# Five batch tiles of 64, 128, 128, 128 and 64 rows in place of seven, the last one's first product begun inside the tile before it, and biases added in other places

### Which function is being tuned?

```python
V, D, F, L, B = 125000, 64, 26, 8, 512
IN_DIM = F * D                      # 1664
HIDDENS = (1024, 1024, 512)
pooled = emb_table[x].sum(axis=2)   # x: (512, 26, 8) random row numbers
feat = pooled.reshape(x.shape[0], -1)
for w1, b1, w2, b2 in layers:       # w1: (1664, h), w2: (h, 1664)
    h = relu(feat @ w1 + b1)
    feat = relu(h @ w2 + b2 + feat)
return sigmoid(feat @ lin_w + lin_b)
```

### Which lines change?

The batch is cut into five tiles. While the fourth tile (128 rows) goes through its second to sixth product, 1, 2, 2, 2 and 2 chunks of the last tile are turned and multiplied with w1 of the first layer into a PSUM bank of their own (`first_acc`); the last four follow when the fourth tile is done. There is a second, smaller `feat` buffer for this. The ring for gathered rows is 64 columns instead of 80 (48 instead of 64 in the last tile), and there are 7 slots for slabs instead of 6. In tiles of 128 rows biases are given to ScalarE's rectifying instructions, now one per chunk, where VectorE added those of the hidden layers and 13 instructions of ScalarE (line 442) added those of the feature layers to the residual. In tiles of 64 rows a matmul against a table of 24 bias rows starts each PSUM bank. VectorE adds the residual in place, and the hidden layers pass it by. All memory buffers and counters that follow from this are left out here.

```diff
-TILES = [128, 128, 64, 64, 64, 32, 32]
+TILES = [64, 128, 128, 128, 64]
 LAST = len(TILES) - 1
 FIRST_ROW = [sum(TILES[:t]) for t in range(len(TILES))]
-REDUCED = {(128, 128): [1, 1, 1, 1, 1, 1], (128, 64): [2, 2, 2, 2, 1, 1], (64, 64): [1, 1, 1, 1, 1, 0],
-           (64, 32): [2, 3, 2, 2, 2, 0], (32, 32): [1, 2, 1, 1, 1, 0]}
-REDUCED_AFTER = [REDUCED[pair] for pair in zip(TILES, TILES[1:])] + [[0] * 6]
-EARLY = [0] + [sum(r) for r in REDUCED_AFTER[:-1]]
+ASIDE = {(128, 64): [1, 2, 2, 2, 2]}
+REDUCED = {(64, 128): [0, 1, 1, 0], (128, 128): [0, 2, 2, 1], (128, 64): [1, 4, 4, 1]}
+REDUCED_IN = [REDUCED[pair] for pair in zip(TILES, TILES[1:])] + [[0] * 4]
+REDUCED_BEFORE = [0] + [sum(r) for r in REDUCED_IN[:-1]]
 BAG_UNITS = [4, 4, 4, 1]
-RING, LAST_RING = 80, 64
+RING, LAST_RING = 64, 48
 AREA = 16
 LOADED_FIRST = 2 * FPC * LOOKUPS
-SLOTS = 6
+SLOTS = 7
...
+    def aside_at(self, p):
+        counts = [] if self.last or not ALL[self.t + 1].aside else ASIDE[self.m, TILES[self.t + 1]]
+        if not p or not counts or not counts[p - 1]:
+            return {}, {}
+        done, count = sum(counts[:p - 1]), counts[p - 1]
+        begin, end = self.head(p), len(self.steps(p)) - 2
+        if p % 2 == 0:
+            units = [u for _, u in self.order_of(p)]
+            begin = self.steps(p).index((units.index(1), 0))
+        if self.turns_at(p) is not None:
+            end = min(end, self.turns_at(p))
+        turned = {begin + (end - begin) * i // count: done + i for i in range(count)}
+        multiplied = {begin + (end - begin) * (2 * i + 1) // (2 * count) + 1: done + i for i in range(count)}
+        return turned, multiplied
...
-            def add(unit, u, out, turned_ap, other):
-                dve.wait_ge(unit_turned, unit + 1)
-                if u >= 2:
-                    dve.wait_ge(unit_ready, unit - 1)
-                nc.vector.tensor_tensor(out, turned_ap, other, ALU.add).then_inc(unit_added, 1)
...
+                for n in range(LAYERS + 1):
+                    for _ in range(REDUCED_IN[t][n]):
                         add_rows(t + 1, done)
                         done += 1
-                    dve.wait_ge(residual_ready, t * LAYERS + n + 1)
-                    blocks = tile.f_blocks()
-                    first = units_before(t, n, True)
-                    for s, b in enumerate(blocks):
-                        add(first + s, first + s, by_side(summed[(first + s) % 2], tile, b),
-                            by_side(turned[(first + s) % 2], tile, b), of_block(feat[:, 0:FC - 1, 0:m], tile, b))
-                    u = first + len(blocks)
-                    add(u, u, summed[u % 2][:, 0:m], turned[u % 2][:, 0:m], feat[:, FC - 1, 0:m])
-                    for _ in range(REDUCED_AFTER[t][2 * n + 1]):
-                        add_rows(t + 1, done)
-                        done += 1
+                    if n < LAYERS:
+                        u = units_before(t, 2 * n + 1)
+                        for b in tile.f_blocks():
+                            add_features(u, of_block(feat[:, 0:FC - 1], tile, b), by_side(turned[u % 2], tile, b))
+                            u += 1
+                        add_features(u, feat[:, FC - 1], turned[u % 2][:, 0:m])
...
+            def rectify_hidden(tile, n, s):
+                b, u = tile.h_blocks(n)[s], units_before(tile.t, 2 * n) + s
+                act.wait_ge(unit_turned, u + 1)
+                if tile.small:
+                    last = nc.scalar.activation(of_block(hidden[:, 0:HC[n], 0:tile.m], tile, b),
+                                                by_side(turned[u % 2], tile, b), ACT.Relu)
+                else:
+                    for i in range(b.chunks):
+                        at = B1[n] + b.base + i
+                        last = nc.scalar.activation(hidden[:, b.base + i, :], turned[u % 2][:, i * P:(i + 1) * P],
+                                                    ACT.Relu, bias=params[:, at:at + 1])
+                last.then_inc(unit_ready, 1)
+            def rectify_features(tile, n, s):
+                feat, blocks = feat_of(tile), tile.f_blocks()
+                act.wait_ge(unit_added, features_before(tile.t, n) + s + 1)
+                if tile.small and s < len(blocks):
+                    features = of_block(feat[:, 0:FC - 1], tile, blocks[s])
+                    last = nc.scalar.activation(features, features, ACT.Relu)
+                elif tile.small:
+                    last = nc.scalar.activation(feat[:, FC - 1], feat[:, FC - 1], ACT.Relu)
+                else:
+                    for k in range(blocks[s].base, blocks[s].base + blocks[s].chunks) if s < len(blocks) else [FC - 1]:
+                        last = nc.scalar.activation(feat[:, k], feat[:, k], ACT.Relu,
+                                                    bias=params[:, B2[n] + k:B2[n] + k + 1])
+                last.then_inc(unit_ready, 1)
...
+            def add_bias(tile, p, s):
+                n, b, m = p // 2, tile.blocks_of(p)[s], tile.m
+                quad = QUAD if p % 2 else HIDDENS[n] // QUADS
+                for j in range(tile.side):
+                    at = j * QUADS // tile.side * quad + b.first
+                    for column in range(0, b.width, quad):
+                        row = (0 if p % 2 else LAYERS * QUADS) + n * QUADS + (at + column) // quad
+                        width, first = min(b.width, quad), (at + column) % quad
+                        last = nc.tensor.matmul(sum_of(tile, p, s)[j * m:(j + 1) * m, column:column + width],
+                                                ident[0:BIAS_ROWS, row:row + 1].to_broadcast([BIAS_ROWS, m]),
+                                                biases[:, first:first + width], start=column == 0, stop=False)
+                return last
+            def first_step(tile, k, stop):
+                use, share = USE[tile.t, 0, k], HIDDENS[0] // tile.side
+                slab = slab_at(HOMES[use], HIDDENS[0])
+                pe.wait_ge(bags_copied, bag_units_before(tile.t) + k + 1)
+                pe.wait_ge(slab_in[HOMES[use]], 16 * loads(use))
+                for j in range(tile.side):
+                    last = nc.tensor.matmul(first_acc[j * tile.m:(j + 1) * tile.m, 0:share], feat_of(tile)[:, k],
+                                            slab[:, j * share:(j + 1) * share], start=False, stop=stop)
+                return last
+            def product(tile, p):
+                t, m, n, side = tile.t, tile.m, p // 2, tile.side
+                order, blocks, steps = tile.order_of(p), tile.blocks_of(p), tile.steps(p)
+                head, turns_at = tile.head(p), tile.turns_at(p)
+                turned_at, multiplied_at = tile.aside_at(p)
+                source = hidden[:, :, 0:m] if p % 2 else feat_of(tile)
+                share = (IN_DIM if p % 2 else HIDDENS[n]) // side
+                before, ends = len(blocks) - 1, len(order) - 1
...
+                if tile.small and head:
+                    begun = add_bias(tile, p, 0)
+                    if p % 2:
+                        begun.then_inc(slabs_used, 1)
+                for i, (at, s) in enumerate(steps):
+                    if i == head:
+                        if p:
+                            turn(tile, p - 1, len(tile.blocks_of(p - 1)) - 1)
+                        if tile.small:
+                            for later in range(1 if head else 0, len(blocks)):
+                                begun = add_bias(tile, p, later)
+                                if p % 2 and later == 0:
+                                    begun.then_inc(slabs_used, 1)
+                    if s == 0:
+                        arrive(at)
+                    last = step(at, s)
+                    if at == ends:
+                        last.then_inc(bank_done, 1)
+                    elif p % 2 == 0 and s == before:
                         last.then_inc(slabs_used, 1)
...
```

More of the change, by code:

```diff
@@ L65, in __init__ @@
         self.side = P // self.m
+        self.small = self.side > 1
         self.lookups = LOOKUPS // self.side
@@ L124, in banks_before, with blocks_of @@
[L124 to L130, removed]
+        return list(enumerate(u for u, count in enumerate(self.bag_units) for _ in range(count)))
+    def blocks_of(self, p):
+        return self.f_blocks() if p % 2 else self.h_blocks(p // 2)
@@ new lines, in order_of, with bankwise, head, steps @@
+    def order_of(self, p):
+        if p % 2:
+            return self.h_order(p // 2)
+        return self.f_order() if p else self.bag_order()
+    def bankwise(self, p):
+        if p % 2:
+            return HC[p // 2] // 2 if self.side == 4 else 4
+        return {1: 3, 2: 1, 4: 4 if p else 1}[self.side]
+    def head(self, p):
+        return HEAD if p and len(self.blocks_of(p - 1)) > 1 else 0
+    def steps(self, p):
+        count, blocks = len(self.order_of(p)), len(self.blocks_of(p))
+        begin, head, whole = (0 if p else self.aside), self.head(p), count - self.bankwise(p)
```

(59 more changed lines are left out.)

309 lines of the change are left out of this document (133 added, 176 removed).

### What did one profiled run look like?

The page is one execution under the profiler, slowest core; times in us unless marked ns, Lnnn a source line. Parts: engine busy times, 40 slices in busy tenths (PEclk is TensorE's granted clock), DMA queues, the critical chain, the costliest instruction groups (busy, mean ns, idle before and its releaser), DMA issues.

```text
span 1118.4 us, 11071 instructions
## 1 busy us (share of the span) xinstructions
PE 590.7 (53%) x4458; PEld 327.9 (29%) x4458; DVE 146.2 (13%) x209; ACT 160.7 (14%) x480; POOL 785.4 (70%) x836
## 2 busy tenths in 40 slices
PE   0000002025999603005999878832787149876788
PEld 0000001012546301002546544421334024443455
DVE  0101010010111201001112210120112101110111
ACT  0000000000321400000313311310223002221312
POOL 6777777777777777777777777777777777777100
PEclk9999997558999956557999989985899669997879
DMA  9921113115263413113362586542466336578684
GB/s 361 393 63 26 27 26 102 26 31 173 65 195 94 137 27 101 27 26 107 116 205 63 179 269 208 178 138 61 160 215 206 102 116 213 175 271 291 217 346 165
DMA packets 69187, 164.93 MB, mean 147 GB/s; under 512 B 18062, under 2 KB 18192, under 8 KB 69136
## 3 DMA queue, kind: packets, MB, share of 16 engines
q1 hardware_dynamic: 39892, 119.87, 30.0%
q0 software_dynamic: 26624, 27.32, 11.8%
q10 hardware_dynamic: 2620, 17.04, 3.9%
HBM read 164.16 MB, written 0.00 MB: 147 GB/s over the span
## 4 chain that ended last, share of the span: by engine, by line
POOL 53%; PE 19%; issue 19%; DMA 6%; ACT 2%; DVE 1%; SPq 0%; ACTq 0%
POOL rows L332 53%; PE acc L520 16%; DMA slot<-w 5%; PE turned L487 2%; ACT feat L442 1%; DMA rows<-table,idx_all 1%; DVE summed L359 1%; PE turned L476 1%; ACT hidden L419 0%; ACT by_batch L413 0%; DVE bags L348 0%; PE lin_ps L609 0%; ACT feat L419 0%; DMA idx_all<-idx 0%; PE turned L496 0%
## 5 line engine op out<-in xcount | busy, mean ns | idle before, releaser
L332 POOL DMA_INDIRECT rows<-table,idx_all x832 | 785.2, 944 | 255.6 <-issue 252.6
L520 PE MATMUL acc<-slot,feat 128*32 128x128 f32 (+4 forms) x2072 | 269.6, 378 | 36.1 <-DMA slot<-w 31.5
L520 PE MATMUL acc<-w_sb,hidden 128*64 128x416 f32 (+3 forms) x1440 | 244.3, 458 | 18.6 <-ACT hidden L419 18.4
L473 PE MATMUL turned<-consts,bags 128*128 128x128 f32 x26 | 7.2, 415 | 367.6 <-DVE bags L348 367.6
L520 PEld LDWEIGHTS acc<-slot,feat 128*64 128x64 f32 (+2 forms) x2072 | 148.5, 146 | 138.3 <-issue 70.7
L348 DVE TENSOR_REDUCE bags<-rows 128x128 f32<-128x512 f32 (+2 forms) x91 | 97.9, 1096 | 484.6 <-DMA rows<-table,idx_all 484.6
L520 PEld LDWEIGHTS acc<-w_sb,hidden 128*32 128x32 f32 (+2 forms) x1440 | 111.9, 142 | 120.2 <-issue 86.7
L473 PEld LDWEIGHTS turned<-consts,bags 128*128 128x128 f32 x26 | 4.4, 203 | 371.7 <-DVE bags L348 285.6
L406 ACT ACTIVATE feat<-turned 128x256 f32<-128x256 f32 (+4 forms) x28 | 10.3, 369 | 523.5 <-PE turned L473 379.9
L413 ACT ACTIVATE by_batch<-acc 128x416 f32<-128x416 f32 (+4 forms) x94 | 40.7, 433 | 217.5 <-PE acc L520 217.4
L476 PE MATMUL turned<-consts,bags 128*128 128x64 f32 (+1 forms) x130 | 21.5, 314 | 90.0 <-DVE bags L348 90.0
(11 more groups left out here) (13 smaller groups left out, 24.9 us busy)
## 6 DMA issues: line engine op xcount, KB each, us to landing
slot<-w SPq DMA_DIRECT2D x175, 512.0 KB, 6.5
slot<-w SPq DMA_DIRECT2D x78, 256.0 KB, 4.1
w_sb<-w ACTq DMA_DIRECT2D x2, 6656.0 KB, 38.2
rows<-table,idx_all POOLq DMA_INDIRECT x832, 2.5
w_sb<-w ACTq DMA_DIRECT2D x1, 3328.0 KB, 58.1
w_sb<-w SPq DMA_DIRECT2D x13, 256.0 KB, 7.1
rows<-w SPq DMA_DIRECT2D x5, 512.0 KB, 7.6
w_sb<-w SPq DMA_DIRECT2D x2, 512.0 KB, 4.4
```

The lines of the kernel that those rows point to most:

```text
L332: nc.gpsimd.indirect_dma_start(rows[:, (chunk.begin + g) * DIM:(chunk.begin + g + 1) * DIM], None, table_d, bass.IndirectOffsetOnAxis(ap=i ...
L473: last = nc.tensor.transpose(out, bag, ident)
L520: last = nc.tensor.matmul(acc[s][j * m:(j + 1) * m, 0:blocks[s].width], source[:, order[at][0], 0:m], weights_at(at)[:, column:column + bl ...
```

### How long did it take before?

| | |
|---|---|
| time, median of 3 runs | 1122.12 us |
| the profiled execution's own time | 1120.2 us |
| its span | 1118.4 us |
| TensorE, matmul busy | 590.7 us (53%) |
| TensorE, weight load busy | 327.9 us (29%) |
| VectorE busy | 146.2 us (13%) |
| ScalarE busy | 160.7 us (14%) |
| GpSimd busy | 785.4 us (70%) |
| DMA, all queues | 164.93 MB, mean 147 GB/s |
| mean granted TensorE clock | 0.852 of full speed |

### Faster or slower?

About level: a run takes 0.30% less time than it did.

| | before | after |
|---|---|---|
| time, median (17 runs each) | 1122.2 us (1119.55 to 1125.73) | 1119.14 us (1117.81 to 1119.99) |
| span of the profiled execution | 1118.4 us | 1117.8 us |
| matmuls busy | 590.7 us | 579.4 us |
| ScalarE busy | 160.7 us | 117.2 us |
| DMA, all queues | 164.93 MB | 130.61 MB |

The ratio is 0.9970 with a 95% interval of 0.9961 to 0.9979: 3 us faster, inside the predicted range, but less than half of the 7 us that were forecast.

A forecast was written before the change was run, and what follows sets the result against it. The prediction took GpSimd's gathers as the bound, last bags landing near 1045 us: first product done at about 1047, then 64.5 and 2 for the result, a span of 1113.5; timed runs lie 2 to 4 above, so 1115 us, range 1105 to 1124.

The forecast's parts named there:

- The gathers set the pace and do not change: Whole kernel: 832 gathers of 1.25 us each before and after, so the last bags still land near 1045 us.
- The last tile behind its first product takes 64.5 us: Last tile, 64 rows: the old fifth tile's 66.5 us from there, with changes of +4, -4 and -2 us.
- bias matmuls (+4): Last tile: 6 banks of 0.75 us and some 2.5 us for hidden layers, 3 of it hidden in waits: +4 us.
- waits for slabs (-4): Last tile: the weights no longer compete with gathers, which takes off 4 us.
- the waits for VectorE and ScalarE (-2): Last tile: VectorE's hop and ScalarE's bias pass go, which takes off 2 us.
- The old bias pass and VectorE's hop are worth 3 us per 128-row tile: Fourth tile, 128 rows: dropping the 13 bias instructions per layer on ScalarE gives back some 3 us.
- The base itself: Fourth tile: about 115 us from its last gather on, near 917 us, taken from the old second tile of 128 rows.
- Nine steps of the next tile's first product with their transposes add some 11 us: Fourth tile: last-tile steps put in at about 1.08 us each lengthen it by some 11 us, ending near 1041 to 1044.
- The last tile's first product is done at about 1047: Last tile: first product done at about 1047 us, the fourth tile ending about when the last bag lands.
- a wrong picture of the gap: End of the fourth tile: it ends near 1041 to 1044 us with nine aside steps done, about when the last bag lands.
- The way to the other side: Fourth tile runs some 8 us past the last gather and bias matmuls are not hidden: 1126 us; slower had chance 0.22.

The follow-up runs named there:

- the kernel whose last bag made TensorE wait 1.3 us: Changed kernel without aside work, with 14 idle-time matmuls before the fourth tile and VectorE adding the last tile's feature biases: 1118.54 us, ratio 0.9944 to the kernel before.

### Why was the prediction right in direction and wrong in size?

The forecast was 1115 us, 7 us faster; measured were 1119.1, 3.1 us faster (ratio 0.9970, 0.9961 to 0.9979).

- **The gathers set the pace and do not change: right.** 832 gathers of 1.25 us in both kernels; the last one was issued at 1040.2 us before and at 1041.4 after.
- **The last tile behind its first product takes 64.5 us: right.** It took 63.3 (1053.0 to 1116.3). Three terms were to change the old 64-row tile's 66.5 us: bias matmuls (+4), waits for slabs (-4), and the waits for VectorE and ScalarE (-2). 7.5 us of bias matmuls appeared, 4.4 us of waits for slabs and 3.4 of waits for ScalarE vanished. A kernel without most bias matmuls (and without aside work) was 3 to 4 us faster, so their price was sized well.
- **The old bias pass and VectorE's hop are worth 3 us per 128-row tile: right.** 117.4 us before, 114.2 in the third tile after. The base itself was put at 115 us, 2 below what the old tile took, and 917 + 115 + 11 - 3 is 1040 and not the 1041 to 1044 us that were said.
- **"Nine steps of the next tile's first product with their transposes add some 11 us": wrong, this is the term that failed.** The fourth tile took 131.0 us, 16.8 more than the third. The matmuls put in show as 9.7 us of steps, 3.4 of transposes, 1.1 of bias (which the sum had left out) and 1.0 of waits for VectorE's sums, 15.2 together; 1.6 us more is a longer start at half clock. So the tile ended at 1046.9 instead of 1041 to 1044 us.
- **"The last tile's first product is done at about 1047": wrong by 6 us.** After a tile that ended at 1046.9, four steps and four transposes were still to come: 1053.0.
- **Behind both stands a wrong picture of the gap.** I took the aside steps to be taken off the end. But from the sum of the fourth tile's last bag (916 us) to the end TensorE is busy 194 of 202 us; its work can be moved there, not saved. And the fourth tile alone ends at 1029.6, 17 us before the last bag is summed (1046.8), just the room that twelve first steps need. With the aside work taken out the kernel took 1116.6 us, a ratio of 0.9943 and on another chip 0.9935: 3 to 4 us less than with it.

The main cause of the outcome: the new tiles make the gain, and the aside work gives half of it back. The kernel before with only the new list of tiles had a ratio of 0.9952 (1118.6 us on a chip where the kernel before took 1123.9). With the new biases, ring and slots as well it was 1 to 2 us faster (0.9943 and 0.9935), and the aside work took 3 to 4 us away (0.9970). The biases gained nothing that the runs show: in the old tiles, with the new ring and slots, the ratio was 1.0018, and in the new tiles the 1 to 2 us are matched by gathers that stood still for 3.7 us with the old ring, while the last tile itself was no shorter with the new biases (67.7 us from the last bag's sum to the end, 66.8 with the old ones). The 3 us that they take off a tile of 128 rows count only where that tile's end is on the path, and no run shows that part alone. Why the new tiles help was read and not tested by itself: from 916 us on the old kernel with the new tiles waited 0.6 us for slabs, where the old last tiles of 64, 32 and 32 rows waited 22.0 us.

The way to the other side that the prediction named, a cold clock and an overrun of 8 us, was half there: the clock was at 0.50 for 4 us at the tile's start and at 0.77 for 4 more, and the tile ended 3 us after the last gather had landed (1043.8). Keeping TensorE busy before it with matmuls that compute nothing gave 2 us.

What is open in part: why the aside work costs more than doing the same steps later. With the start of the fourth tile at full clock in both kernels, the nine steps lengthen it by 15.3 us; behind the tile they take 13.8. The 1.5 us between are about what the interruptions show: in the chain of waits, eight matmul instructions of 416 columns behind an aside step take 2.99 us and eight elsewhere 2.79, which for nine steps would be 1.8 us. In the profiled executions the first product ends 3.3 us later with aside work (1053.0 for 1049.7); the rest of that is a longer stretch at half clock (1.0) and a later start of the fourth tile (0.8), and these differ from execution to execution. None of the parts was tested by itself.

### What carries over to other kernels?

Before work is moved ahead of a wait, add up the engine's busy time from the last outside event that it depends on to the end: if it is near 100%, only less work on that engine, or an earlier event, helps. Look at the granted clock in stretches of a few microseconds on both sides of a wait that you shorten or create: here TensorE waited 1.3 to 1.8 us for the last bag in three kernels and began the longest unshared stretch at half clock, and in one of them two idle-time matmuls repaired it. Before you blame an edit for a wait, look where both of its ends moved: the idle-time matmuls that were worth 2 us by themselves made a kernel without aside work 2 to 3 us slower, but in its trace TensorE came no earlier; the last gather was issued 2.2 us later, and the wait and the slow clock followed. And leave the last small transfers that everything waits for free of large prefetches.

### What did the runs show of the hardware?

- **The clock can fall on short gaps.** In the kernel whose last bag made TensorE wait 1.3 us, followed by waits of 0.3, 0.7 and 0.7 us (busy 2.16 us of the 4 us from 1048), the granted clock was 0.53 in the next 4 us, with TensorE fully busy just before. With one matmul more in the first gap and one behind the first product (busy 3.69 of the same 4 us) it stayed at 1.00, and the kernel was 3.6 us faster (ratio 0.9912 for 0.9944). The busy share of one such stretch doesn't decide it: the kernel without most bias matmuls was busy 2.30 us of the 4 us from 1048 (3.29 of the 4 before) and kept 1.00. Its wait for the last bag was 0.7 us; in the three kernels whose clock fell there in the given order of tiles it was 1.3, 1.5 and 1.8. The Trainium skill, "TensorE: Matmul & The Clock Gate" (Part 1, the HAM clock gate), says that "the default state is throttled, and activity releases the throttle"; the traces agree: 0.50 at the end of the 9.8 us wait before the fourth tile, 1.00 from 924 us on, and 1.00 throughout where idle-time matmuls filled that wait.
- **The price of a cold start of the last tile is large.** With tiles of 128, 128, 128, 64 and 64 rows, filling matmuls while waiting for the last bags took the ratio from 0.9957 to 0.9904: 6 us. In the profiled executions the stretch from the last sum to the end was 67.7 us in place of 72.3; 67.7 at full clock and 72.1 after the fall also stand in the two kernels of the given order without aside work, without and with idle-time matmuls.
- **Gathers land later beside weight streaming.** From the issue of the last gather to the start of its sum it is 5.6 to 6.4 us in six profiles in which twelve slabs of 512 KB were issued between 1030 and 1050 us (the DMA engines' busy share is 0.93 to 1.01 from 1040 to 1044), and 2.5 to 3.1 us in three with two slabs (0.56 to 0.63). In the changed kernel, where that share is 0.14, its last gather landed after 2.4 us. No run changed the loads of the slabs alone.
- **The gathers' pace differs a little between profiles.** 944 ns each in nine of them and 946 in five, evenly from the first on, which moves the last gather by about 2 us; the cause is open.
- **Together** (no aside work, tiles 128, 128, 128, 64, 64, filled gaps, VectorE's bias in the last tile) this gave 1110.64 us, ratio 0.9885 (0.9868 to 0.9902); the change as it was made has 0.9970, which is 9 us more.
